# Reordered first projection group, later key weights, halved normalising and row means through DRAM in a fused attention and gate kernel

## Chip, cores and metric

The kernel runs on all 8 NeuronCores of one Trainium2 chip. Each core computes 1,024 of 8,192 rows; no core talks to another. The metric is the device time in microseconds (us) of the slowest core. The engines are TensorE (PE, with its weight loads as PEld), VectorE (DVE), ScalarE (ACT), GpSimd (POOL) and SyncE (SP).

## What is computed

With xn = layernorm(x) (rows of 2,048, no scale or shift), the reference is

```
q, k, v = xn Wq^T, xn Wk^T, xn Wv^T          (16 heads of 128)
p = softmax(30 tanh(q k^T / sqrt(128) / 30))  over j <= i, i - j < 1024
s = (p v) Wo^T
alpha_o = mean over i of |W[o, i]|;  bw = sign(W) * alpha
g = silu(xn bw^T + bias)
y = x + s * g
```

Weights are 2048 x 2048. A core loads its own 1,024 rows and the 1,024 before them (a slab of 16 x tiles of 128 rows), as the window needs both.

## The kernel before

**x tiles.** `prog_sync` issues 16 loads of 128 rows (1 MB each) into a ring of 6 buffers (L173); x tiles 0 to 7 are the own rows, 8 to 15 those before. For each, DVE takes the statistics (L549, L552, L554), POOL makes the reciprocal root (L230) and the shift (L232) and writes the normalised bf16 tile `xn_tm` in one instruction (L237), PE transposes it in 16 pieces into PSUM (L327), and ACT copies the two halves to `xn_fm` (L483). POOL runs this loop in order and issues the weight loads from inside it: `load(w_v(0))` ahead of the loop, `load(w_k(0))` after x tile 1, `load(w_q(0))` after x tile 7, the next group's after 12 and 14 (L221). A weight load reads 2 MB of f32 and writes 1 MB of bf16 into a ring of five.

**Projection group 0.** Twenty PSUM tiles, T0 to T19, are worked on by PE in a written-out order (`block0`, `follow0`): for each block of four x tiles two V tiles (L345, 32 matmuls of 256 columns, two x tiles each), then two K tiles (L335, 16 matmuls of 512 columns, four x tiles each). T0 and T1 are the V tiles of block 0, T2 and T3 its K tiles, T4 to T7 the same of block 1, T8 to T11 the Q tiles (L354), T12 to T19 blocks 2 and 3. After T0 come the transposes of x tiles 2 and 3, after T1 that of 4, and so on, one for each PSUM tile up to x tile 15 after T12. A V tile first waits until ACT has copied the x tiles it reads (`xev`). ACT empties each PSUM tile (L508, L511, L515) and after it copies the x tiles that PE transposed behind that tile. Matmuls on zeros (`idle_run`, L310) fill the time ahead of T0. Wk must have landed at T2, Wq at T8.

**Groups 1 to 7.** In each of the 20 steps PE does one PSUM tile of the next group's projections and a piece of the attention of the group before (scores L374, L377, values L389); ACT does tanh and exp (L492, L498), DVE empties PSUM and masks and normalises.

**Row means.** Rows of W come through `nat` in 32 loads from SP (`nat_load`, L179); DVE sums |w| in groups 1 to 7 (`abs_rows`). Alpha has to stand along the free dimension on all partitions. So DVE spreads four columns of sums over the diagonal (`diagonals`, L572), PE multiplies that by a matrix of 1/2048 in f32 (L449), and DVE copies the result to `alpha_b` (L657), once for each of the four column blocks `ob`.

**Gate stage.** 36 PSUM tiles: for each `ob` the alpha tile and eight tiles of xn times sign(W) (L457). The remaining attention (group 7, 18 pieces) goes with the first 20 of the 36. DVE multiplies by alpha (L671), POOL adds the bias (L278), ACT takes tanh (L531), DVE forms z (L649). DVE also makes the signs of the next block after tiles 3 and 6 of each block (`signs`, L579), on which the first tile of that block waits (L452). After this stage come 32 output tiles (L470).

Of the kernel before, what the change touches and what calls it, by code (L numbers as in the profile page):

```python
# [7 lines left out]
F32 = mybir.dt.float32  # L8
# [22 lines left out]
    "ident_ld", "const_ld", "half_set", "idle_set", "act_set", "x_st", "x_mv", "x_rstd", "x_nmr", "xn_done", "xtr_mm", "xev",  # L31
    "ones_set", "proj_mm", "ev_act", "ev_dve", "s_mm", "tanh_done", "exp_done", "mask_done",
    "pv_mm", "rc_done", "norm_done", "o_tr", "abs_row", "abs_sum", "diag_set", "sgn_done", "bias_half", "u_done",
    "th_done", "z_done", "out_done", 
)
SEM_RINGS = {"x_ld": NXB, "w_ld": NW, "bias_ld": 4, "nat_ld": 1, "xr_ld": NXR, "y_st": NY}


def build_nc():
# [8 lines left out]
    wfr = nc.dram_tensor("wfr", [D, D], F32, kind="ExternalInput").ap()  # L48
    biasb = nc.dram_tensor("biasb", [128, D], F32, kind="ExternalInput").ap()
# [3 lines left out]
    meanh = nc.dram_tensor("meanh", [128, 128], F32, kind="ExternalInput").ap()  # L53
# [13 lines left out]
    meanm = nc.alloc_sbuf_tensor("meanm", [128, 128], F32)  # L67
# [19 lines left out]
    diag = nc.alloc_sbuf_tensor_at("diag", [128, 4, 128], F32, offset=at(k_fm[0]) + 6144)  # L87
# [24 lines left out]
    def T_ffn(ob, i):  # L112
        return 160 + 9 * ob + i

    def T_out(n):
        return 196 + n
# [52 lines left out]
    def prog_sync(e):  # L169
        for t in range(16):  # L170
            if t >= NXB:
                e.wait_ge(S["xn_done"], t - NXB + 1)
# [36 lines left out]
        for n in range(32):  # L209
            ob, tc = n // 8, n % 8  # L210
            e.wait_ge(S["out_done"], n + 1)
            e.dma_start(out=y[tc * 128:tc * 128 + 128, ob * 512:ob * 512 + 512],
                        in_=out_st[n % NY][:]).then_inc(R["y_st"][n % NY], 16)
            if n + NXR < 32:
                xr_load(n + NXR)
        for i in range(NY):
            e.wait_ge(R["y_st"][i], 16 * ((32 - i + NY - 1) // NY))

    def prog_gpsimd(e):
# [8 lines left out]
        for t in range(16):  # L228
# [44 lines left out]
        for ob in range(4):  # L273
            e.wait_ge(S["bias_half"], ob + 1)
            for tc in range(8):
                n = 8 * ob + tc
                e.wait_ge(S["ev_dve"], T_ffn(ob, 1 + tc) - 19)
# [6 lines left out]
            e.wait_ge(S["proj_mm"], T_ffn(ob, 8) + 1)  # L284
# [18 lines left out]
    def prog_tensor(e):  # L303
# [102 lines left out]
        idle_run(16)  # L406
        x_transpose(1)
        idle_run(4)
        for T in range(20):
            if T == 0:  # L410
                e.wait_ge(R["w_ld"][w_v(0) % NW], w_val(w_v(0)))
            if T == 2:
# [3 lines left out]
            a, i = block0(T)  # L416
            if a is None:
                q_tile(0, T, i % 2, i // 2)
            elif i < 2:
# [23 lines left out]
        e.wait_ge(S["const_ld"], 16 * 3)  # L443
        for ob in range(4):
            T = T_ffn(ob, 0)
            bank_free(T)
            e.wait_ge(S["diag_set"], ob + 1)
            for j in range(4):
                m = e.matmul(pr_ps[:, T % 2, j * 128:j * 128 + 128], meanm[:], diag[:, j], start=True, stop=True)  # L449
            m.then_inc(S["proj_mm"], 1)  # L450
            attention(7, 9 * ob)
            e.wait_ge(S["sgn_done"], 2 * (ob + 1))  # L452
            for tc in range(8):
                T = T_ffn(ob, 1 + tc)
# [5 lines left out]
                attention(7, 9 * ob + 1 + tc)  # L460
# [13 lines left out]
    def prog_scalar(e):  # L474
# [28 lines left out]
        for T in range(20):  # L503
            e.wait_ge(S["proj_mm"], T + 1)
            a, i = block0(T)
            if a is None:
                oc, qb = i % 2, i // 2
                e.copy(q_fm[0][:, oc, qb * 512:qb * 512 + 512], pr_ps[:, T % 2]).then_inc(S["ev_act"], 1)  # L508
            elif i < 2:
                j = 2 * ((a + 2) % 4) + i  # L510
# [22 lines left out]
        for ob in range(4):  # L533
            for i in range(9):

                if i >= 2:
                    gate(8 * ob + i - 2)
                elif i == 0 and ob >= 1:
                    gate(8 * ob - 1)
                if 9 * ob + i < 18:  # L540
                    group(7, 9 * ob + i)
        gate(31)

    def prog_vector(e):
        e.memset(q_fm[0][:, 0, 0:512], 0.0).then_inc(S["idle_set"], 1)
        for t in range(16):
# [12 lines left out]
        e.wait_ge(S["xn_done"], 16)  # L559
# [9 lines left out]

        def diagonals(ob):  # L570
            for j in range(4):
                m = e.tensor_scalar(diag[:, j], ident[:], asum[:, 0, 4 * ob + j:4 * ob + j + 1], None, ALU.mult)  # L572
            m.then_inc(S["diag_set"], 1)
# [40 lines left out]
        for g in range(1, NG):  # L614
            p = g % 2
            for t in range(20):
# [13 lines left out]
                if g == 7 and t == 18:  # L630
                    e.wait_ge(S["abs_sum"], 1)

                    e.wait_ge(S["s_mm"], 18 * 7)
                    diagonals(0)
# [17 lines left out]
        for ob in range(4):  # L652
            T = T_ffn(ob, 0)
            e.wait_ge(S["proj_mm"], T + 1)
            if ob >= 1:
                e.wait_ge(S["ev_dve"], T - 20)
# [48 lines left out]
def _prep_in_maps(L0_attn_x, L0_attn_Wq, L0_attn_Wk, L0_attn_Wv, L0_attn_Wo,  # L705
# [19 lines left out]
    meanm = np.full((128, 128), 1.0 / 2048.0, dtype=np.float32)  # L725
# [13 lines left out]
    "wfr": wfr, "biasb": biasb, "vcol": vc, "trih": tri, "identh": ident, "meanh": meanm,  # L739
# [10 lines left out]
```

## Time and profile before

| | us |
|---|---|
| median of 3 runs (lowest, highest) | 964.73 (963.43, 965.52) |
| the profiled execution's own time | 963.08 |
| its span, slowest core (core 6) | 961.5 |
| spans of all cores | 959.3 to 961.5 |
| PE busy | 937.8 |
| DVE, ACT, POOL busy | 352.6, 355.0, 117.7 |

The span runs from the first to the last instruction of a core; 1.6 us lie around it in the profiled execution. PE is busy 98% of the span, by the modelled ends of its matmuls, and that includes the matmuls on zeros at the start.

### The profile page before, as it was taken

The page shows a single profiled execution, that of the slowest core. Times are in us where ns is not written, and L with a number is a line of the kernel's source. Part 1 is how long each engine was busy: PE and PEld are TensorE (multiplying, and loading weights), DVE is VectorE, ACT ScalarE, POOL GpSimd, SP SyncE. Part 2 cuts the span into 40 slices and gives each one's busy share as a digit, 9 for nine tenths or more (in the row PEclk, how much of TensorE's full clock was granted, in tenths as well). Part 3 has the DMA queues.
Part 4 walks back from the last instruction along what each step waited for, and adds up shares of the span by engine and source line. Part 5 has one row for each costly group of instructions (what it writes and reads, how often), then busy time and mean ns, then how long its engine had stood idle before and what let it go on. Part 6 is the DMA issues. An engine that isn't in the chain of part 4 may idle for free.

```text
span 961.5 us, 16307 instructions; the slowest of 8 cores (959.3 to 961.5 us)
## 1 busy us (share of the span) xinstructions
PE 937.8 (98%) x6384; PEld 577.9 (60%) x6492; DVE 352.6 (37%) x750; ACT 355.0 (37%) x374; POOL 117.7 (12%) x129
## 2 busy tenths in 40 slices
PE   7899999999999999999999999999999999999998
PEld 3566548755864785586578558656855554444443
DVE  3662023233332322333233333333335575443333
ACT  2355154534434443444444244435436651100000
POOL 4473000000000000000000000000003344420000
PEclk9799999999999999999999999999999999999999
DMA  9996084352334325143441615333042517559972
GB/s 236 301 292 131 1 153 78 59 107 50 73 72 94 73 51 121 49 73 72 94 72 34 118 49 93 72 77 68 6 83 56 94 24 163 88 96 225 226 210 77
DMA packets 40523, 98.75 MB, mean 103 GB/s; under 512 B 20224, under 2 KB 20480, under 8 KB 33280
## 3 DMA queue, kind: packets, MB, share of 16 engines
q0 software_dynamic: 5760, 41.95, 27.0%
q1 hardware_dynamic: 34112, 55.59, 21.0%
q8 instruction: 53, 0.87, 0.4%
q10 hardware_dynamic: 576, 0.17, 0.1%
q14 instruction: 22, 0.18, 0.1%
HBM read 127.05 MB, written 8.39 MB: 141 GB/s over the span
## 4 chain that ended last, share of the span: by engine, by line
PE 94%; DMA 2%; issue 1%; DVE 1%; ACT 1%; POOL 0%; SPq 0%; DVEq 0%; ACTq 0%; POOLq 0%
PE pr_ps L345 23%; PE pr_ps L335 23%; PE pr_ps L354 11%; PE pr_ps L470 11%; PE pr_ps L457 11%; PE o_ps L389 7%; PE s_ps L374 5%; DMA xbuf<-xs 2%; PE s_ps L377 1%; PE s_ps L327 1%; ACT xn_fm L483 0%; PE pr_ps L449 0%; DVE stats L549 0%; POOL xn_tm L237 0%; DVE om L685 0%
## 5 line engine op out<-in xcount | busy, mean ns | idle before, releaser
L492 ACT ACTIVATE s_ps<-s_ps 128x1024 f32<-128x1024 f32 x144 | 145.2, 1008 | 346.6 <-PE s_ps L374 193.9
L345 PE MATMUL pr_ps<-wring,xn_fm 128*128 128x256 bf16 x2048 | 238.4, 276 | 6.8 <-ACT xn_fm L483 3.6
L335 PE MATMUL pr_ps<-xn_fm,wring 128*128 128x512 bf16 x992 | 227.5, 379 | 1.7
L345 PEld LDWEIGHTS pr_ps<-wring,xn_fm 128*128 128x128 bf16 x2048 | 201.8, 99 | 39.4 <-issue 7.5
L335 PEld LDWEIGHTS pr_ps<-xn_fm,wring 128*128 128x128 bf16 x1024 | 99.2, 98 | 111.6
L498 ACT ACTIVATE ebuf<-s_ps 128x1024 bf16<-128x1024 f32 x144 | 147.5, 1025 | 21.2 <-ACT s_ps L492 0.8
L354 PE MATMUL pr_ps<-xn_fm,wring 128*128 128x512 bf16 x496 | 113.4, 379 | 0.8
L457 PE MATMUL pr_ps<-wring,xn_fm 128*128 128x512 bf16 x498 | 112.4, 379 | 0.9
L470 PE MATMUL pr_ps<-wring,o_fm 128*128 128x512 bf16 x501 | 110.1, 379 | 0.6
L621 DVE CAST k_fm<-pr_ps 128x512 bf16<-128x512 f32 x56 | 38.7, 692 | 181.3 <-PE pr_ps L335 181.3
L624 DVE CAST v_aug<-pr_ps 128x512 bf16<-128x512 f32 x56 | 38.7, 692 | 144.9 <-PE pr_ps L345 144.9
L470 PEld LDWEIGHTS pr_ps<-wring,o_fm 128*128 128x128 bf16 x512 | 50.1, 98 | 60.4
L457 PEld LDWEIGHTS pr_ps<-wring,xn_fm 128*128 128x128 bf16 x512 | 49.7, 98 | 58.1 <-issue 0.3
L354 PEld LDWEIGHTS pr_ps<-xn_fm,wring 128*128 128x128 bf16 x512 | 49.6, 98 | 57.8
L374 PE MATMUL s_ps<-q_fm,k_fm 128*128 128x512 bf16 (+3 forms) x254 | 72.9, 339 | 1.4
L389 PEld LDWEIGHTS o_ps<-v_aug,ebuf 128*128 128x128 bf16 x1152 | 67.9, 97 | 7.6 <-issue 1.4
L389 PE MATMUL o_ps<-v_aug,ebuf 128*128 128x129 bf16 x1152 | 70.6, 219 | 1.1 <-DVE ebuf L594 0.7
L549 DVE BATCH_NORM_STATS2 stats<-xbuf 128x6 f32<-128x512 f32 x64 | 39.6, 681 | 26.9 <-DMA xbuf<-xs 26.8
L685 DVE TENSOR_TENSOR om<-pr_ps,xn_fm 128x512 f32<-128x512 f32 x32 | 22.1, 692 | 60.5 <-PE pr_ps L470 60.5
L628 DVE CAST q_fm<-pr_ps 128x512 bf16<-128x512 f32 x28 | 19.4, 692 | 66.2 <-PE pr_ps L354 66.2
L278 POOL TENSOR_TENSOR ubuf<-ubuf,bias_sb 128x512 f32<-128x512 f32 x24 | 36.3, 1512 | 56.5 <-DVE ubuf L671 54.6
L671 DVE TENSOR_TENSOR ubuf<-pr_ps,alpha_b 128x512 f32<-128x512 f32 x32 | 22.1, 691 | 51.9 <-PE pr_ps L457 51.6
(48 smaller groups left out, 457.1 us busy)
## 6 DMA issues: line engine op xcount, KB each, us to landing
xbuf<-xs SPq DMA_DIRECT2D x16, 1024.0 KB, 17.2
nat<-wfr SPq DMA_DIRECT2D x32, 512.0 KB, 6.8
wring<-wv POOLq DMA_DIRECT2D x8, 1024.0 KB, 10.7
wring<-wk POOLq DMA_DIRECT2D x8, 1024.0 KB, 11.0
wring<-wq POOLq DMA_DIRECT2D x8, 1024.0 KB, 11.7
wring<-wf POOLq DMA_DIRECT2D x8, 1024.0 KB, 10.4
wring<-wo POOLq DMA_DIRECT2D x8, 1024.0 KB, 14.5
xr<-xs SPq DMA_DIRECT2D x32, 256.0 KB, 11.6
```

The lines of the kernel that those rows point to most:

```text
L335: m = e.matmul(pr_ps[:, T % 2], w[:, dk, oc * 128:oc * 128 + 128], xn_fm[:, dk, nb * 512:nb * 512 + 512], start=(dk == 0), stop=(dk == 15))
L345: m = e.matmul(pr_ps[:, T % 2, c * 256:c * 256 + 256], xn_fm[:, dk, rows:rows + 128], w[:, dk], start=(dk == 0), stop=(dk == 15))
L354: m = e.matmul(pr_ps[:, T % 2], w[:, dk, oc * 128:oc * 128 + 128], xn_fm[:, dk, 1024 + nb * 512:1024 + nb * 512 + 512], start=(dk == 0), s ...
L374: m = e.matmul(bank[:, 0:cut], k_fm[p][:, h, (kc + s) * 128:(kc + s + 1) * 128], q_fm[p][:, h, q0:q0 + cut], start=True, stop=True)
L389: m = e.matmul(o_ps[:, j, 0:129], ebuf[:, 9 * qB + slot_of(c), j * 128:j * 128 + 128], v_aug[p][:, 4 * qB + c, h, 0:129], start=(c == j), ...
L457: m = e.matmul(pr_ps[:, T % 2], xn_fm[:, dk, 1024 + tc * 128:1024 + tc * 128 + 128], w_half(w_f(ob, dk // 8))[:, dk % 8], start=(dk == 0), ...
L470: m = e.matmul(pr_ps[:, T % 2], o_fm[:, dk, tc * 128:tc * 128 + 128], w_half(w_o(ob, dk // 8))[:, dk % 8], start=(dk == 0), stop=(dk == 15))
L492: e.activation(s_ps[:, b:b + 2], s_ps[:, b:b + 2], AF.Tanh, scale=float(SCALE / CAP)).then_inc(S["tanh_done"], 1)
L498: e.activation(ebuf[:, 2 * k:2 * k + 2], s_ps[:, b:b + 2], AF.Exp, scale=float(CAP)).then_inc(S["exp_done"], 1)
L549: m = e.bn_stats(stats[:, t % 2, 6 * c:6 * c + 6], xbuf[t % NXB][:, 512 * c:512 * c + 512])
L621: m = e.tensor_copy(k_fm[p][:, oc, nb * 512:nb * 512 + 512], pr_ps[:, T % 2])
L624: m = e.tensor_copy(v_aug[p][:, 2 * j:2 * j + 2, :, 0:128], pr_ps[:, T % 2].rearrange("p (c h d) -> p c h d", c=2, h=2))
```

## The change

In group 0 the four V tiles of the own rows come first (T0 to T3), then their four K tiles (T4 to T7), the Q tiles (T8 to T11), and then the other rows as before. T0, T1 and T2 are each followed by two transposes, with three matmuls on zeros ahead of each; T3 to T10 by one. Wk is asked for after x tile 5 instead of 1, Wq after 8 instead of 7. The shift is now the negated mean, made by DVE, and POOL normalises in two halves, (x - mean) * rstd, each of which signals; a transpose waits for its half. The alpha tiles, the diagonals and the matrix of 1/2048 are gone: the row sums are laid out so that partition p holds rows 16p to 16p+15, DVE scales them, SP writes them to a DRAM buffer (128 x 16) and reads each block of 512 back onto all partitions, into four buffers. The gate stage has 32 PSUM tiles, and its attention pieces follow the first 20 of them.

```diff
     def T_ffn(ob, i):
-        return 160 + 9 * ob + i
+        return 160 + 8 * ob + i
...
-    def block0(T):
-        if 8 <= T < 12:
-            return None, T - 8
-        return ((T if T < 8 else T - 4) // 4), T % 4
+    def tile0(T):
+        if T < 4:
+            return "v", T // 2, T % 2
+        if T < 8:
+            return "k", (T - 4) // 2, T % 2
+        if T < 12:
+            return "q", (T - 8) // 2, T % 2
+        return ("v" if T % 4 < 2 else "k"), 2 + (T - 12) // 4, T % 2
...
     def follow0(T):
-        if T == 0:
-            return (2, 3)
-        return (T + 3,) if T <= 12 else ()
+        if T < 3:
+            return (2 * T + 2, 2 * T + 3)
+        return (T + 5,) if T <= 10 else ()
...
+        def alpha_load(ob):
+            row = means[32 * ob:32 * ob + 32].rearrange("p b -> (p b)")
+            e.dma_start(out=alpha[ob][:], in_=row.partition_broadcast(128)).then_inc(R["alpha_ld"][ob], 16)
...
-            e.dma_start(out=nat[:], in_=wfr[(k // 2) * 128:(k // 2) * 128 + 128,
-                                           (k % 2) * 1024:(k % 2) * 1024 + 1024]).then_inc(R["nat_ld"][0], 16)
+            e.dma_start(out=nat[:], in_=wfr.rearrange("(p b) d -> b p d", b=16)[
+                k // 2, :, (k % 2) * 1024:(k % 2) * 1024 + 1024]).then_inc(R["nat_ld"][0], 16)
...
+            if U == 26:
+                e.wait_ge(S["mean_set"], 1)
+                e.dma_start(out=means, in_=asum[:, 1]).then_inc(S["mean_st"], 16)
+                e.wait_ge(S["mean_st"], 16)
+                alpha_load(0)
             if U == 27:
+                for ob in range(1, 4):
+                    alpha_load(ob)
...
-            e.tensor_scalar(mv[:, t, 4:5], mv[:, t, 0:1], mv[:, t, 3:4], -1.0, ALU.mult, ALU.mult).then_inc(
-                S["x_nmr"], 1)
-            e.wait_ge(S["x_nmr"], t + 1)
...
-            e.tensor_scalar(xn_tm[:, t % NXT], xbuf[t % NXB][:], mv[:, t, 3:4], mv[:, t, 4:5],
-                            ALU.mult, ALU.add).then_inc(S["xn_done"], 1)
-            if t == 1:
+            for half in range(2):
+                c = slice(1024 * half, 1024 * half + 1024)
+                e.tensor_scalar(xn_tm[:, t % NXT, c], xbuf[t % NXB][:, c], mv[:, t, 4:5], mv[:, t, 3:4],
+                                ALU.add, ALU.mult).then_inc(S["xn_done"], 1)
+            if t == 5:
                 load(w_k(0), wk[0])
-            if t == 7:
+            if t == 8:
                 load(w_q(0), wq[0])
...
-        idle_run(16)
+        idle_run(14)
...
             for t in follow0(T):
+                if T < 3:
+                    idle_run(3)
                 x_transpose(t)
...
         for ob in range(4):
-            T = T_ffn(ob, 0)
-            bank_free(T)
-            e.wait_ge(S["diag_set"], ob + 1)
-            for j in range(4):
-                m = e.matmul(pr_ps[:, T % 2, j * 128:j * 128 + 128], meanm[:], diag[:, j], start=True, stop=True)
-            m.then_inc(S["proj_mm"], 1)
-            attention(7, 9 * ob)
             e.wait_ge(S["sgn_done"], 2 * (ob + 1))
...
+            e.tensor_scalar(mv[:, t, 4:5], mv[:, t, 0:1], -1.0, None, ALU.mult)
...
-            e.tensor_copy(alpha_b[:], pr_ps[:, T % 2]).then_inc(S["ev_dve"], 1)
...
-            if ob < 3:
-                diagonals(ob + 1)
+            e.wait_ge(R["alpha_ld"][ob], 16)
```

## Rows read from the trace of the kernel before

**Rows 1.** Spans and mean granted clock of cores 5 and 6.
```profile
core 5: 960.5 us, clock 0.996
core 6: 961.5 us, clock 0.994
```
**Rows 2.** Waits of PE over the whole span, core 6: total, times, longest.
```profile
PE s_ps L327 <- POOL xn_tm L237: 3.9, 2, 2.9
PE pr_ps L345 <- ACT xn_fm L483: 3.6, 2, 1.9
PE pr_ps L345 <- DMA wring<-wv: 3.2, 1, 3.2
PE o_ps L389 <- DVE ebuf L594: 0.7, 1, 0.7
```
**Rows 3.** Timeline of PE in group 0, core 6: start, duration, instruction, idle before.
```profile
23.97 5.32 PE L345 MATMUL pr_ps<-wring,xn_fm 128*128 128x256 bf16 x32 [3.20 <-DMA wring<-wv]
29.12 1.06 PE L327 MATMUL s_ps<-ident,xn_tm 128*128 128x128 bf16 x16
33.07 1.05 PE L327 MATMUL s_ps<-ident,xn_tm 128*128 128x128 bf16 x16 [2.89 <-POOL xn_tm L237]
35.84 6.53 PE L345 MATMUL pr_ps<-wring,xn_fm 128*128 128x256 bf16 x32 [1.72 <-ACT xn_fm L483]
42.21 1.06 PE L327 MATMUL s_ps<-ident,xn_tm 128*128 128x128 bf16 x16
...
55.29 1.06 PE L327 MATMUL s_ps<-ident,xn_tm 128*128 128x128 bf16 x16
58.22 3.65 PE L345 MATMUL pr_ps<-wring,xn_fm 128*128 128x256 bf16 x32 [1.87 <-ACT xn_fm L483]
...
88.68 3.66 PE L345 MATMUL pr_ps<-wring,xn_fm 128*128 128x256 bf16 x32
...
93.06 3.66 PE L345 MATMUL pr_ps<-wring,xn_fm 128*128 128x256 bf16 x32
```
**Rows 4.** Busy time by engine, PEclk, DMA share and GB/s, 36 to 39 us, core 6.
```profile
36.00:39.00 3.00, 3.00 (x16) 2.13 (x15) 2.51 (x6) 0.00 (x0) 1.31 (x3) 0.50 1.02 322
```
**Rows 5.** Timeline of ACT behind T4, core 6.
```profile
55.54 0.59 ACT L511 CAST v_aug<-pr_ps 128x512 bf16<-128x512 f32 x1 [1.97 <-PE pr_ps L345]
56.03 1.93 ACT L483 COPY xn_fm<-s_ps 128x1024 bf16<-128x1024 bf16 x2
```
**Rows 6.** Timeline of PE, core 5: T0, transposes, T5, first scores of group 1's steps.
```profile
25.48 6.57 PE L345 MATMUL pr_ps<-wring,xn_fm 128*128 128x256 bf16 x32 [3.64 <-DMA wring<-wv]
31.88 1.95 PE L327 MATMUL s_ps<-ident,xn_tm 128*128 128x128 bf16 x32
...
56.69 3.65 PE L345 MATMUL pr_ps<-wring,xn_fm 128*128 128x256 bf16 x32 [1.87 <-ACT xn_fm L483]
...
119.28 0.22 PE L374 MATMUL s_ps<-q_fm,k_fm 128*128 128x128 bf16 x1
```
**Rows 7.** Timeline of DVE and POOL, core 6: x tile 3's statistics and normalising.
```profile
26.36 2.47 DVE L549 BATCH_NORM_STATS2 stats<-xbuf 128x6 f32<-128x512 f32 x4 [6.65 <-DMA xbuf<-xs]
...
30.77 2.05 POOL L237 TENSOR_SCALAR xn_tm<-xbuf,mv 128x2048 bf16<-128x2048 f32 x1 [0.17 <-POOL mv L232]
```
**Rows 8.** DMA issues of the first 60 us, core 6: KB, us to landing.
```profile
wring<-wk POOLq DMA_DIRECT2D x1, 1024.0 KB, 16.5
wring<-wq POOLq DMA_DIRECT2D x1, 1024.0 KB, 15.5
nat<-wfr SPq DMA_DIRECT2D x1, 512.0 KB, 27.4
```
**Rows 9.** The chain that ended last, in order of time, core 6: start, us, alpha tiles 0 and 3.
```profile
715.06 0.95 PE pr_ps L449 x8
...
817.57 0.89 PE pr_ps L449 x8
```
**Rows 10.** Timeline of DVE ahead of column block 3, core 6: the signs.
```profile
815.50 2.29 DVE L579 TENSOR_SCALAR wring<-wring 128x4096 bf16<-128x4096 bf16 x1
```

More of the change, by code:

```diff
@@ L48, in build_nc @@
     wfr = nc.dram_tensor("wfr", [D, D], F32, kind="ExternalInput").ap()
+    means = nc.dram_tensor("means", [128, 16], F32, kind="Internal").ap()
     biasb = nc.dram_tensor("biasb", [128, D], F32, kind="ExternalInput").ap()
@@ L86, in build_nc @@
     bias_sb = nc.alloc_sbuf_tensor_at("bias_sb", [128, 3, 512], F32, offset=at(k_fm[0]))
-    diag = nc.alloc_sbuf_tensor_at("diag", [128, 4, 128], F32, offset=at(k_fm[0]) + 6144)
+    alpha_at = [at(alpha_b), at(k_fm[0]) + 6144, at(q_fm[0]), at(q_fm[0]) + 2048]
+    alpha = [nc.alloc_sbuf_tensor_at(f"alpha{i}", [128, 512], F32, offset=alpha_at[i]) for i in range(4)]
     ubuf = nc.alloc_sbuf_tensor_at("ubuf", [128, 2, 512], F32, offset=at(v_aug[0]))
@@ L282, in prog_gpsimd @@
                         S["bias_half"], 1)
-            e.wait_ge(S["proj_mm"], T_ffn(ob, 8) + 1)
+            e.wait_ge(S["proj_mm"], T_ffn(ob, 7) + 1)
             if ob == 0:
@@ L321, in x_transpose @@
         def x_transpose(t):
-            e.wait_ge(S["xn_done"], t + 1)
             if t >= 2:
@@ L325, in x_transpose @@
             for half in range(2):
+                e.wait_ge(S["xn_done"], 2 * t + half + 1)
                 for dk in range(8 * half, 8 * half + 8):
@@ L411, in prog_tensor @@
                 e.wait_ge(R["w_ld"][w_v(0) % NW], w_val(w_v(0)))
-            if T == 2:
+            if T == 4:
                 e.wait_ge(R["w_ld"][w_k(0) % NW], w_val(w_k(0)))
@@ L415, in prog_tensor @@
                 e.wait_ge(R["w_ld"][w_q(0) % NW], w_val(w_q(0)))
[L416 to L419, printed above, removed]
+            kind, a, i = tile0(T)
+            if kind == "q":
+                q_tile(0, T, i, a)
+            elif kind == "v":
                 e.wait_ge(S["xev"], 8 * a + 4 * i + 4)
@@ L423, in prog_tensor @@
             else:
-                k_tile(0, T, i - 2, (a + 2) % 4)
+                k_tile(0, T, i, (a + 2) % 4)
             for t in follow0(T):
+                if T < 3:
+                    idle_run(3)
                 x_transpose(t)
@@ L459, in prog_tensor @@
                 m.then_inc(S["proj_mm"], 1)
-                attention(7, 9 * ob + 1 + tc)
+                attention(7, 8 * ob + tc)
         e.wait_ge(S["o_tr"], 16 * 32)
@@ L504, in prog_scalar @@
             e.wait_ge(S["proj_mm"], T + 1)
[L505 to L510, printed above, removed]
+            kind, a, i = tile0(T)
+            nb = (a + 2) % 4
+            if kind == "q":
+                e.copy(q_fm[0][:, i, a * 512:a * 512 + 512], pr_ps[:, T % 2]).then_inc(S["ev_act"], 1)
+            elif kind == "v":
+                j = 2 * nb + i
                 e.copy(v_aug[0][:, 2 * j:2 * j + 2, :, 0:128],
@@ L513, in prog_scalar @@
             else:
-                nb = (a + 2) % 4
-                e.copy(k_fm[0][:, i - 2, nb * 512:nb * 512 + 512], pr_ps[:, T % 2]).then_inc(S["ev_act"], 1)
+                e.copy(k_fm[0][:, i, nb * 512:nb * 512 + 512], pr_ps[:, T % 2]).then_inc(S["ev_act"], 1)
             for t in follow0(T):
@@ L533, in prog_scalar @@
         for ob in range(4):
[L534 to L541, printed above, removed]
+            for i in range(8):
+                if 8 * ob + i >= 1:
+                    gate(8 * ob + i - 1)
+                if 8 * ob + i < 18:
+                    group(7, 8 * ob + i)
         gate(31)
@@ L553, in prog_vector @@
             e.wait_ge(S["x_st"], 2 * t + 2)
+            e.tensor_scalar(mv[:, t, 4:5], mv[:, t, 0:1], -1.0, None, ALU.mult)
             e.tensor_scalar(mv[:, t, 5:6], mv[:, t, 1:2], EPS, None, ALU.add).then_inc(S["x_mv"], 1)
-        e.wait_ge(S["const_ld"], 16 * 3)
+        e.wait_ge(S["const_ld"], 16 * 2)
         for h in range(2):
             e.tensor_copy(v_aug[0][:, :, h, 128:129], vcol_sb[:])
-        e.wait_ge(S["xn_done"], 16)
+        e.wait_ge(S["xn_done"], 32)
         for h in range(2):
@@ L568, in abs_rows @@
                             apply_absolute_value=True).then_inc(S["abs_row"], 1)
[L570 to L573, printed above, removed]
         def signs(ob, half):
@@ L629, in prog_vector @@
                 m.then_inc(S["ev_dve"], 1)
[L630 to L634, printed above, removed]
                 attention(g - 1, t)
@@ L643, in prog_vector @@
                         e.tensor_tensor(asum[:, 0], asum[:, 0], asum[:, 1], ALU.add).then_inc(S["abs_sum"], 1)
+                        e.wait_ge(S["abs_sum"], 1)
+                        e.tensor_scalar(asum[:, 1], asum[:, 0], 1.0 / D, 0.0, ALU.mult, ALU.add).then_inc(
+                            S["mean_set"], 1)
                     elif t in (10, 11):
@@ L652, in prog_vector @@
         for ob in range(4):
[L653 to L656, printed above, removed]
-            e.tensor_copy(alpha_b[:], pr_ps[:, T % 2]).then_inc(S["ev_dve"], 1)
-            if ob >= 1:
-                gate(8 * ob - 1)
-            attention(7, 9 * ob)
-            if ob < 3:
-                diagonals(ob + 1)
+            e.wait_ge(R["alpha_ld"][ob], 16)
             for tc in range(8):
                 n = 8 * ob + tc
-                T = T_ffn(ob, 1 + tc)
+                T = T_ffn(ob, tc)
                 e.wait_ge(S["proj_mm"], T + 1)
-                if tc == 0:
-                    e.wait_ge(S["ev_dve"], T - 20)
                 if n >= 2:
                     e.wait_ge(S["z_done"], n - 1)
-                e.tensor_tensor(ubuf[:, n % 2], pr_ps[:, T % 2], alpha_b[:], ALU.mult).then_inc(S["ev_dve"], 1)
-                attention(7, 9 * ob + 1 + tc)
-                if tc >= 1:
+                e.tensor_tensor(ubuf[:, n % 2], pr_ps[:, T % 2], alpha[ob][:], ALU.mult).then_inc(S["ev_dve"], 1)
+                attention(7, 8 * ob + tc)
+                if n >= 1:
                     gate(n - 1)
@@ L724, in _prep_in_maps @@
     ident = np.eye(128, dtype=ml_dtypes.bfloat16)
-    meanm = np.full((128, 128), 1.0 / 2048.0, dtype=np.float32)
     in_maps = []
```

20 lines of the change are left out of this document (8 added, 12 removed).

## The prediction

> **What bounds the kernel now.** I read the cores first: all eight lie within 2.2 us and at nearly full clock, core 6 the slowest, core 5 1.0 us shorter [rows 1]. The chain that ended last runs almost only through PE, so time is won only by giving PE less to do or by closing its gaps. The waits of PE say where gaps are: the opening, with 3.9 us for normalised x tiles, 3.6 us for ACT's copies, 3.2 us for Wv, and one later wait of 0.7 us for DVE's masks [rows 2]. All else between the first score and the last matmul is dense. So two stages are to be priced: group 0, and the alpha tiles with that one wait.
>
> The timeline of group 0 shows how the opening goes in core 6 [rows 3]. T0 starts at 23.97 when Wv is there, takes 5.15 us to the next transposes at 29.12 at a lowered clock, the transposes of x tile 3 wait for POOL, and T1 starts at 35.84, 1.72 us after them. T1 takes 6.37 us (42.21 less 35.84) because the granted clock has fallen: it is 0.50, thus 1.2 GHz, from 36 to 39 us [rows 4], behind two idle stretches of 2.89 and 1.72 us. From 42.21 on PE has one more gap, 1.87 us ahead of T5 at 58.22. Full-clock steps: a transposed x tile costs under 1 us, a V tile and a transposition together 4.38 us (88.68 to 93.06); with 3.49 for a V tile, 0.89 is the transposition.
>
> **The opening, step by step.** In the new order each of T0, T1, T2 is followed by 3 zero matmuls, a transposition, 3 zero matmuls, a transposition, and then a V tile that may not start before ACT has copied both x tiles. PE has 2 x (0.65 + 0.89) = 3.1 us of this (0.65 is 3/16 of a 3.49 us tile). ACT has more. Behind T4 its own rows show the pattern: PSUM copy 0.25 us after the tile's end (55.29), x copies from 56.03, 0.74 us after it, 1.93 us for one x tile, and T5 begins 0.26 us after they end [rows 3, 5]. With 0.5 us more ahead of the first transposition's half the first pair of copies begins at 1.25 us; two pairs end at about 5.05; the next V tile starts 5.3 us after the end of the one before. POOL is not the bound here: x tile 3 takes 6.5 us from the start of its statistics to its normalised end (26.36 to 32.82) [rows 7], less 0.4 for the shift that POOL no longer makes. Without Wk in the way x tiles 3 to 7 land about 3.1 us apart from some 24 us on (an estimate: in rows of the DVE timeline that is the spacing where no weights are in flight), so tiles 3 and 5 are ready at about 30 and 37 us, before PE asks at 31 and 40.
>
> Sum from the end of T0, called E: T1 at +5.3, T2 at +5.3 + 3.49 + 5.3 = +14.1, T3 at +22.9, its end at +26.4, the transposition of x tile 8, T4 at +27.3. Seven steps T4 to T10 with a transposition each, 4.36 us (estimate between V and K tiles), 30.5; then T11 to T19 and the first tile of group 1, ten of 3.47, 34.7. The first scores come at E + 92.5. Before, they come 62.6 us after T5 starts (core 5: 56.69 to 119.28) [rows 6].
>
> In core 6, E is 29.12: scores at 121.6 against 58.22 + 62.6 = 120.8, a **loss of 0.8 us**. In core 5, T0 ran at the low clock for its whole length and E is 31.88: scores at 124.4 against 119.28, a **loss of 5.1 us** [rows 6]. The old order forgives a late T0, since it then waits for x tiles anyway; the new one is a chain of PE and ACT from E on and forgives nothing. It gains the lowered clock of T1 and the gap ahead of T5, and pays 5.3 - 1.8 = 3.5 us twice more for double copies.
>
> Halving on POOL is costed at nothing: two halves cost between 2.05 us in all and 2.05 more at worst for nobody who is late, because ACT is the later one. If that cover goes, the lower price is 0 and the upper 2 us for each of tiles 3, 5 and 7. The added negation on DVE is a one-column instruction beside statistics of 2.47 us [rows 7].
>
> **Weights.** Wk is asked for behind x tile 5, at about 37 us. The two weight loads of the opening that are listed took 16.5 and 15.5 us to land [rows 8]; so Wk is there at 52 to 54 us and T4 asks at 29.12 + 27.3 = 56.4 in core 6, 59.1 in core 5. No wait, with 3 us to spare. Wq is behind Wk in POOL's queue: about 63 us, T8 asks after 73. x tile 11 is the tightest of the rest: with all three weight blocks ahead of it, each worth some 7 us of the shared queues, it lands near 63 and is normalised by 69, when PE asks for it; I take 0, at most 0.5 us. The Trainium skill (DMA: Bandwidth & Descriptors, Anatomy of one DMA) fits a transfer of this queue as 2.0 us plus its bytes at 436 GB/s, 4.4 us for a block of 1 MB as an estimate, and by that Wk would be there at 41 us. The rows say more than three times as much, as the loads share the engines with x tiles, and I go by them; the sum is the same by both, and only the chance of the last rival hangs on it.
>
> **The gate stage.** The four alpha tiles go: 0.95 + 3 x 0.89 = 3.6 us of PE on the path [rows 9]. The 0.7 us wait for the masks goes too, since two full tiles now stand between the last scores and the values that need the masks, where a short alpha tile and a full one stood [rows 2]. What is late next: the signs of the next block. For block 3 DVE works on them from 815.50 for 2.29 us, to 817.79 [rows 10]; PE ended the tile before at 817.57 and spent 0.89 us on alpha [rows 9]. Without alpha it waits 0.35 us with the semaphore. For block 1, where normalising an attention piece stands ahead of the signs, I estimate 0.2 us, for block 2 nothing. Net **gain 3.6 + 0.7 - 0.55 = 3.8 us**. The copies and diagonals that DVE loses were beside PE. On SP the means take a write, its landing and one load at step 15 of group 7, and three more loads at step 19. Queued behind them are the transposing loads of attention output and the bias loads, each wanted 15 us or more later; alpha 0 has five steps of some 3.9 us. If writing and reading took up to 27.4 us, the longest landing in the rows [rows 8], DVE would keep two PSUM tiles and PE would lose some 6 us; lower bound 0, and I take 0, as nothing crowds the queues there. The strided reads of W keep their size.
>
> **Sum.** Core 6: 961.5 + 0.8 - 3.8 = 958.5. Core 5: 960.5 + 5.1 - 3.8 = 961.8, now the slowest; the same working puts all others lower. That is 0.3 us over the span of the profiled execution, whose own time, 963.08, is 1.65 under the median of the three. On the median, **965.0 us**. About 0.2%, 1.9 us, is what a measurement can tell from no change: faster is below 962.8, slower above 966.7.
>
> **Rivals.** *Early T0.* If Wv lands a little sooner without Wk behind it in the queue, or T0 keeps its clock, E falls in the slow cores. At full clock core 5's T0 takes 3.5 and not 6.4 us: 958.9, and 1 us less wait makes 957.9. Times 962.1 to 961.1; I name 961.4. For it: E now sets the whole opening. Against it: Wk was asked for 9 us after Wv and stood behind it, and the zero matmuls ahead of T0 get fewer, so PE idles longer before it.
>
> *A fallen clock in the new gaps.* Three gaps of about 2.2 us stand ahead of T1, T2 and T3. The gap of 1.87 ahead of T5 cost no clock [rows 3]; 2.89 and 1.72 with one transposition between cost T1 2.9 us. The zero matmuls speak against it. It decides if it strikes the core with the latest T0 once: 965.0 + 2.9 = 967.9, slower.
>
> *Wk late.* T4 waits if Wk lands after 59 us in core 5, thus if it takes over 22 us. At 27.4 us as the row loads took [rows 8] that is 64.4 and a wait of 5 us: 970.
>
> *The change doesn't do what it says.* x tile 3 may come no sooner, if Wv alone slows it: then its transposition at 33.07 costs core 6 1.6 us, but core 5 asks for it only at 34, and the time stays 965.
>
> **Chances.** The sum, 0.42 (its own range 963.4 to 966.6, with the fourth rival in it); early T0, 0.30; fallen clock, 0.23; Wk late, 0.05. Faster 0.30, same 0.42, slower 0.28. The range reaches over early T0 and one fallen clock, with half a microsecond for core to core scatter at either end: 960.5 to 968.5.
>
> **What would show it.** Right, if the new timeline has T1, T2 and T3 about 8.8 us apart, each behind a gap of 2.2 us put down to ACT's copies; if T4 starts 27.3 us after T0 ends with no wait for Wk; if there are 32 gate tiles without L449 and a wait of 0.3 to 0.4 us for signs ahead of blocks 1 or 3. The price of T0 shows between cores: spans must rise with the end of T0, one for one. It is wrong if T1 to T3 stand closer than 8 us, if PEclk falls in them, or if DVE waits for an alpha load.

## The result and the profile after

The changed kernel takes 968.42 us (median of 7 runs) against 964.64 us before: a ratio of 1.0038, 95% interval 1.0027 to 1.005. It is **slower by 3.7 us**, about twice what a measurement can tell from no change. The prediction's likeliest case had said 965.0 and no change, and slower had a chance of 0.28; the time lies inside the range by 0.1 us. Two of the 7 runs, 1118.1 and 1090.9 us, had one die at a granted clock of 0.84 to 0.89, and ratios and intervals here leave such runs out.

The spans of the cores rose from 959.3 to 961.5 us to 962.5 to 965.4 us, all of them. Core 7 is now the slowest. This is the view of cores after, to be held beside [rows 1]:

```profile
core 5: 963.5 us, clock 0.992
core 7: 965.4 us, clock 0.992
```

Both cores have a lower mean clock than the 0.994 to 0.996 of before. The waits of PE over the whole span, core 7, answer to [rows 2]:

```profile
PE pr_ps L362 <- ACT xn_fm L495: 6.2, 3, 2.1
PE pr_ps L362 <- DMA wring<-wv: 5.5, 1, 5.5
PE s_ps L344 <- POOL xn_tm L254: 2.5, 2, 1.9
PE o_ps L327 <- DVE q_fm L553: 1.9, 1, 1.9
PE pr_ps L469 <- DVE wring L583: 0.5, 1, 0.5
```

The reader is to see three gaps of 2.1 us where there were two, no wait for Wk, no wait for masks (0.7 us before), and a new one of 0.5 us for signs. The timeline of PE in group 0, core 7, shows T0 to T4, for comparison with [rows 3]. L362 is a V tile, L344 a transposition, L327 the zero matmuls, L352 a K tile:

```profile
27.40 5.57 PE L362 MATMUL pr_ps<-wring,xn_fm 128*128 128x256 bf16 x32 [5.48 <-DMA wring<-wv]
32.80 0.81 PE L327 MATMUL o_ps<-q_fm 128*128 128x512 bf16 x3
33.45 1.06 PE L344 MATMUL s_ps<-ident,xn_tm 128*128 128x128 bf16 x16
34.34 0.81 PE L327 MATMUL o_ps<-q_fm 128*128 128x512 bf16 x3
34.99 1.06 PE L344 MATMUL s_ps<-ident,xn_tm 128*128 128x128 bf16 x16
38.06 5.32 PE L362 MATMUL pr_ps<-wring,xn_fm 128*128 128x256 bf16 x32 [2.01 <-ACT xn_fm L495]
43.22 0.81 PE L327 MATMUL o_ps<-q_fm 128*128 128x512 bf16 x3
...
48.58 3.65 PE L362 MATMUL pr_ps<-wring,xn_fm 128*128 128x256 bf16 x32 [2.12 <-ACT xn_fm L495]
52.06 0.81 PE L327 MATMUL o_ps<-q_fm 128*128 128x512 bf16 x3
...
57.42 5.32 PE L362 MATMUL pr_ps<-wring,xn_fm 128*128 128x256 bf16 x32 [2.12 <-ACT xn_fm L495]
62.58 1.06 PE L344 MATMUL s_ps<-ident,xn_tm 128*128 128x128 bf16 x16
63.48 3.62 PE L352 MATMUL pr_ps<-xn_fm,wring 128*128 128x512 bf16 x16
```

T1 and T3 take 5.16 us from start to the next start (38.06 to 43.22, 57.42 to 62.58), T2 takes 3.48 (48.58 to 52.06). Each of the slow ones costs 1.67 us. The busy times by stretch, core 7, with the granted clock third from the end, give the reason:

```profile
39.00:41.00 2.00, 2.00 (x11) 1.44 (x10) 2.00 (x4) 0.00 (x0) 1.73 (x4) 0.50 1.00 336
49.00:51.00 2.00, 2.00 (x21) 1.79 (x19) 0.70 (x4) 0.00 (x0) 1.61 (x4) 1.00 1.03 209
59.00:61.00 2.00, 2.00 (x11) 1.40 (x10) 0.00 (x0) 0.00 (x0) 1.66 (x2) 0.50 0.99 225
```

In T1 and T3 the clock is at 0.50, 1.2 GHz, and in 2 us 11 matmuls are done; in T2 it is at 2.4 GHz and 21 are done. Over the eight cores 19 of the 24 tiles T1 to T3 ran slow. The ACT timeline of core 7 behind T1, beside [rows 5], shows what PE waits for:

```profile
43.47 0.59 ACT L523 CAST v_aug<-pr_ps 128x512 bf16<-128x512 f32 x1 [5.56 <-PE pr_ps L362]
44.56 3.76 ACT L495 COPY xn_fm<-s_ps 128x1024 bf16<-128x1024 bf16 x4 [0.51 <-PE s_ps L344]
```

The copies of two x tiles start 1.34 us after T1's end at 43.22 and end 5.10 us after it. The sum had 1.25 and 5.05.

The first scores of core 7 (the first L391 in its PE timeline) show what the opening lost, the rest of the span what the gate stage won:

```profile
128.59 0.22 PE L391 MATMUL s_ps<-q_fm,k_fm 128*128 128x128 bf16 x1
```

In core 7 they came at 119.74 us before and come at 128.59 now: 8.85 us later. Behind them the span had 960.4 - 119.74 = 840.7 us and has 965.4 - 128.59 = 836.8: 3.9 us less. In core 5 they moved from 119.28 [rows 6] to 126.61, 7.3 us, and the rest shrank by 4.3 us. Over the eight cores the median of the rest fell by 4.1 us, from 840.7 to 836.6. The difference between what the opening lost and what the rest won is the longer span: 5.0 us in core 7.

### The profile page after: what moved, and what is told of

The parts are those of the page before. It is cut to its first block, busy times and chain, and to the rows that moved or that the text cites. A ratio compares the mean times of both kernels' runs of the same rounds, so it can differ in the third digit from the quotient of the medians.

```text
span 965.4 us, 16369 instructions; the slowest of 8 cores (962.5 to 965.4 us)
## 1 busy us (share of the span) xinstructions
PE 943.9 (98%) x6476; PEld 575.8 (60%) x6476; DVE 345.8 (36%) x747; ACT 355.3 (37%) x374; POOL 118.0 (12%) x129
## 4 chain that ended last, share of the span: by engine, by line
PE 95%; DMA 3%; issue 1%; ACT 1%; DVE 0%; DVEq 0%; ACTq 0%; POOLq 0%
PE pr_ps L362 24%; PE pr_ps L352 23%; PE pr_ps L482 11%; PE pr_ps L371 11%; PE pr_ps L469 11%; PE o_ps L406 7%; PE s_ps L391 5%; DMA wring<-wv 2%; PE s_ps L394 1%; DMA xbuf<-xs 1%; PE s_ps L344 1%; ACT xn_fm L495 1%; DVE wring L583 0%; PE o_ps L327 0%; DVE om L676 0%
## 5 line engine op out<-in xcount | busy, mean ns | idle before, releaser
L362 PE MATMUL pr_ps<-wring,xn_fm 128*128 128x256 bf16 x2048 | 238.9, 276 | 11.7 <-ACT xn_fm L495 6.2
L352 PE MATMUL pr_ps<-xn_fm,wring 128*128 128x512 bf16 x1024 | 231.0, 379 | 0.0
L362 PEld LDWEIGHTS pr_ps<-wring,xn_fm 128*128 128x128 bf16 x2048 | 202.0, 99 | 45.3 <-issue 12.6
L352 PEld LDWEIGHTS pr_ps<-xn_fm,wring 128*128 128x128 bf16 x1024 | 99.2, 98 | 111.7
L371 PE MATMUL pr_ps<-xn_fm,wring 128*128 128x512 bf16 x512 | 114.6, 379 | 0.0
L391 PE MATMUL s_ps<-q_fm,k_fm 128*128 128x512 bf16 (+3 forms) x288 | 80.7, 344 | 0.0
L662 DVE TENSOR_TENSOR ubuf<-pr_ps,alpha 128x512 f32<-128x512 f32 x32 | 22.1, 691 | 59.0 <-PE pr_ps L469 58.9
## 6 DMA issues: line engine op xcount, KB each, us to landing
wring<-wv POOLq DMA_DIRECT2D x8, 1024.0 KB, 10.5
```

What stands on the lines that cost most here:

```text
L352: m = e.matmul(pr_ps[:, T % 2], w[:, dk, oc * 128:oc * 128 + 128], xn_fm[:, dk, nb * 512:nb * 512 + 512], start=(dk == 0), stop=(dk == 15))
L362: m = e.matmul(pr_ps[:, T % 2, c * 256:c * 256 + 256], xn_fm[:, dk, rows:rows + 128], w[:, dk], start=(dk == 0), stop=(dk == 15))
L371: m = e.matmul(pr_ps[:, T % 2], w[:, dk, oc * 128:oc * 128 + 128], xn_fm[:, dk, 1024 + nb * 512:1024 + nb * 512 + 512], start=(dk == 0), s ...
L391: m = e.matmul(bank[:, 0:cut], k_fm[p][:, h, (kc + s) * 128:(kc + s + 1) * 128], q_fm[p][:, h, q0:q0 + cut], start=True, stop=True)
```

## The experiments

All ratios are to the kernel before, measured beside it on the same chip; its medians were 963.9, 963.3 and 963.9 us. "V tile slow" means over 4.9 us in the timeline, where 3.65 is full clock.

**e1_old_opening: which half loses.**

```diff
-        if T < 4:
-            return "v", T // 2, T % 2
...
+        if 8 <= T < 12:
+            return "q", (T - 8) // 2, T % 2
+        a = (T if T < 8 else T - 4) // 4
+        return ("v" if T % 4 < 2 else "k"), a, T % 2
...
-        if T < 3:
-            return (2 * T + 2, 2 * T + 3)
-        return (T + 5,) if T <= 10 else ()
+        if T == 0:
+            return (2, 3)
+        return (T + 3,) if T <= 12 else ()
```

with the loads, the zero matmuls and the single normalising instruction of before.

> The changed kernel with the opening of the kernel before: its order of tiles, 16 zero matmuls and none between transpositions, Wk behind x tile 1, Wq behind 7, each x tile normalised in one instruction (the negated mean stays on DVE). The means through DRAM stay. Theory 1, that the opening loses and the gate stage gains: the stretch from the first scores to the end is 4.1 to 4.3 us shorter than before, so about 960.4 us against 964.6 before, and the first scores come at 119 to 121 us. Theory 2, that the means through DRAM or the strided row loads cost something that cancels the alpha tiles: 963 or more.

Measured: 959.5 us, 0.9954 (0.994 to 0.9967). First scores at 118.7 to 121.3 us, as before. In its slowest core, 4, the rest is 958.0 - 121.34 = 836.7 us. So theory 1 stands: the means through DRAM alone are worth 4.4 us, and the new opening costs the 0.0084 between e1 and the change, 8 us. The only PE wait behind 100 us is the one for signs:

```profile
PE pr_ps L462 <- DVE wring L576: 0.5, 1, 0.5
```

**e2_fill: is it the gaps that bring the clock down.**

```diff
                     idle_run(3)
                 x_transpose(t)
+            if T < 3:
+                idle_run(9)
```

> The changed kernel with nine more zero matmuls (about 1.95 us at full clock) behind the second transposition after T0, T1 and T2, in the gap in which PE waits for ACT's copies. Theory A, that the clock falls because of those gaps: T1, T2 and T3 take 3.5 us each from start to next start, not 5.16, the spacing of T1 to T3 is 8.8 us, and the time falls by 3.3 to 5 us, to about 964.5. Theory B, that the clock falls whatever stands in the gap, from T0's long wait or from load on the chip: T1 to T3 stay at 5.16 in most cores and the time stays at 968.4, or rises a little if the zero matmuls run at the low clock and end after ACT.

Measured: 963.3 us, 0.9992 (0.9982 to 1.0001), 4.4 us (0.0046) less than the changed kernel by doing more work. All 24 tiles T1 to T3 took 3.65 us. The PE timeline of core 4:

```profile
35.77 2.11 PE L327 MATMUL o_ps<-q_fm 128*128 128x512 bf16 x9
37.94 3.65 PE L362 MATMUL pr_ps<-wring,xn_fm 128*128 128x256 bf16 x32
...
46.80 3.65 PE L362 MATMUL pr_ps<-wring,xn_fm 128*128 128x256 bf16 x32 [0.18 <-issue]
...
55.65 3.65 PE L362 MATMUL pr_ps<-wring,xn_fm 128*128 128x256 bf16 x32 [0.18 <-issue]
```

The spacing is 8.86 and 8.85 us, which is the prediction's 8.8. Its first scores came at 122.6 to 125.2 us. Theory A holds; the fallen clock is worth the difference.

**e3_split: is the gap itself needed.** A V tile's first 16 matmuls read one x tile, the other 16 the next.

```diff
-                e.wait_ge(S["xev"], 8 * a + 4 * i + 4)
...
             for c in range(2):
                 rows = (2 * j + c) * 128
+                if xev is not None:
+                    e.wait_ge(S["xev"], xev + 2 * c + 2)
```

(xev is 8 * a + 4 * i in group 0.)

> The changed kernel, but a V tile of group 0 waits for the copies of its first x tile ahead of its first 16 matmuls and for those of its second ahead of the other 16, not for both at the start. Theory A, that PE waits for ACT's copies with work at hand and that this gap brings the clock down: the gap of 2.1 us shrinks to some 0.3 and another of 0.2 in the middle, the spacing of T1 to T3 falls from 10.5 to about 7.1 us, and the time to about 958.5. Theory B, that ACT's chain alone sets the spacing and the clock falls anyway: the spacing stays over 8 us, the time over 964.

Measured: 962.5 us, 0.9984 (0.9976 to 0.9993). Theory A was right on the gap and on the clock of T1 to T3, and wrong on the time. Timeline of PE in core 0:

```profile
33.42 3.74 PE L364 MATMUL pr_ps<-wring,xn_fm 128*128 128x256 bf16 x32 [0.17 <-ACT xn_fm L496]
...
40.42 3.74 PE L364 MATMUL pr_ps<-wring,xn_fm 128*128 128x256 bf16 x32 [0.17 <-ACT xn_fm L496]
...
47.42 3.74 PE L364 MATMUL pr_ps<-wring,xn_fm 128*128 128x256 bf16 x32 [0.17 <-ACT xn_fm L496]
...
54.17 3.40 PE L352 MATMUL pr_ps<-xn_fm,wring 128*128 128x512 bf16 x15 [2.12 <-DMA wring<-wk]
...
68.66 0.61 PE L344 MATMUL s_ps<-ident,xn_tm 128*128 128x128 bf16 x8 [2.40 <-POOL xn_tm L254]
```

The spacing is 7.0 us. But T4 now waits 2.1 us for Wk, and the transposition of an x tile at 68.66 us waits 2.4 us for POOL. In core 0 T4 starts 8.9 us sooner than in the changed kernel (63.09 there), in spite of that wait, and the first scores come 4.2 us sooner (124.05 against 128.21). Behind the wait for POOL, T7 ran at the low clock:

```profile
70.28 5.30 PE L352 MATMUL pr_ps<-xn_fm,wring 128*128 128x512 bf16 x16
```

So it was in five of the eight cores, those that waited 1.8 us or more for POOL there. The x tile is number 11, the one that the prediction called the tightest and had normalised by 69 us. The late loads stood behind the gaps all along.

**e4_wk_early: what the later Wk is worth.** `t == 5` and `t == 8` back to 1 and 7.

> The changed kernel with Wk asked for behind x tile 1 and Wq behind 7 again. Theory A, that from T0 on the opening is a chain of PE and ACT only: x tiles 3 and 5 come 2 to 7 us later, PE waits for x tile 3 or 4 in some cores, at most 2 us, and the time is 968 to 970. Theory B, that Wk behind Wv is what delays T0, so that asking for it later is worth something by itself: T0 starts 1 us or more later than in the changed kernel and the time is 970 or more. Theory C, that the late Wk is what costs: 966 or less.

Measured: 968.3 us, 1.0046 (1.0033 to 1.0058). That cannot be told from the change. x tiles do come later. In core 1 the transposition of x tile 5 waits 1.6 us for POOL (0.57 us of it between its halves), and the gap for ACT gets shorter by 0.8 us:

```profile
43.38 0.61 PE L344 MATMUL s_ps<-ident,xn_tm 128*128 128x128 bf16 x8 [1.06 <-POOL xn_tm L254]
44.55 0.61 PE L344 MATMUL s_ps<-ident,xn_tm 128*128 128x128 bf16 x8 [0.57 <-POOL xn_tm L254]
46.51 3.65 PE L362 MATMUL pr_ps<-wring,xn_fm 128*128 128x256 bf16 x32 [1.35 <-ACT xn_fm L495]
```

So T2 starts 11.7 us behind T1 there, 1.2 us more than the 10.5 us behind a slow tile in the changed kernel. But such waits come in cores whose T0 ended early (29.5 us in core 1). The two longest cores, 0 and 7, have the latest T0, ending at 32.7 and 32.4 us, and wait for no x tile behind it; they set the time.

T0 starts at 24.3 and 26.6 us in cores 1 and 0, where the changed kernel has 25.9 and 24.9: Wk behind Wv is not what delays T0.

**e5_old_split: the same split in the old order.** e1 with e3's edit.

> e1_old_opening (old opening, means through DRAM) with the wait of a V tile split, as in e3_split. Theory A, that in the old order PE is the bound from T2 on and its gap of 1.87 us ahead of T5 is pure loss: that gap goes but for 0.3 us, T4 to T5 as before otherwise, and the time falls by 1.5 us against e1, to about 958.0. Theory B, that x tiles are the bound there too: a wait for POOL's x tiles takes the gap's place later, and the time stays at 959.5.

Measured: 958.5 us, 0.994 (0.9927 to 0.9953). That is 0.0014, 1.3 us, under e1, which the intervals alone don't part. The timeline of PE in core 5 shows the gap ahead of T5 gone, and the slow T2 that replaces a slow T1 in part of the cores:

```profile
40.61 1.28 PE L339 MATMUL s_ps<-ident,xn_tm 128*128 128x128 bf16 x16 [2.29 <-POOL xn_tm L249]
41.69 5.11 PE L347 MATMUL pr_ps<-xn_fm,wring 128*128 128x512 bf16 x16
47.53 3.62 PE L347 MATMUL pr_ps<-xn_fm,wring 128*128 128x512 bf16 x16
51.87 3.66 PE L359 MATMUL pr_ps<-wring,xn_fm 128*128 128x256 bf16 x32
56.26 3.83 PE L359 MATMUL pr_ps<-wring,xn_fm 128*128 128x256 bf16 x32
```

First scores come at 117.1 to 119.0 us, in e1 at 118.7 to 121.3. Theory A, with the size it named.

**e6_fill_t0 and e7_old_split_t0: does the order forgive a late T0.** Both get 20 zero matmuls instead of 4 behind x tile 1.

```diff
         x_transpose(1)
-        idle_run(4)
+        idle_run(20)
```

> e2_fill (new order, gaps behind T0 to T2 filled) with 20 zero matmuls instead of 4 ahead of T0, 3.5 us more at full clock. Theory A, that the new order is a chain from the end of T0 and the lowered clock of T0 comes from the 3 to 5 us wait ahead of it: T0 takes 3.65 us in all cores and the time falls by what T0 gives, 1.7 to 2.9 us, against e2, to about 961. Theory B, that something behind T0 has slack: T0 is faster and the time stays at 963.3.

> e5_old_split with the same 20 zero matmuls ahead of T0. Theory A, that the old order forgives a late T0 because it waits for x tiles 3 and 4 anyway: T0 takes 3.65 us, PE waits that much longer for x tile 3 and 4, and the time is within 1 us of e5_old_split. Theory B, that it is one chain as in the new order: 1.7 to 2.9 us less than e5.

T0 took 3.65 us in 7 of 8 cores of e6 and in all 8 of e7. In the new order this showed: 962.1 us, 0.9984 (0.9975 to 0.9993), 0.8 us by the ratios (1.2 by the medians) under e2, and first scores at 120.2 to 123.5 us against 122.6 to 125.2. The slowest core, 2, is the one whose T0 stayed slow, behind a gap that the zeros did not reach over. Its PE timeline:

```profile
25.86 5.32 PE L362 MATMUL pr_ps<-wring,xn_fm 128*128 128x256 bf16 x32 [2.73 <-DMA wring<-wv]
```

That is less than the 1.7 to 2.9 us expected; the sign is theory A's and the size is not settled. In the old order no gain can be told: e7 took 958.0 us, 0.9942 (0.9929 to 0.9954), where e5 had 958.5 us and 0.9940. PE waits longer for the x tiles, and behind these waits the clock falls about as often: T1 is slow in five cores of e7 (4.58 to 5.12 us) and T2 in two, where in e5 T2 is in six and T1 in none. In core 0 of e7 T0 is done at full clock, then x tile 3 is late and T1 slow:

```profile
24.86 3.65 PE L359 MATMUL pr_ps<-wring,xn_fm 128*128 128x256 bf16 x32 [0.21 <-DMA wring<-wv]
33.59 1.36 PE L339 MATMUL s_ps<-ident,xn_tm 128*128 128x128 bf16 x16 [4.18 <-POOL xn_tm L249]
34.74 5.05 PE L359 MATMUL pr_ps<-wring,xn_fm 128*128 128x256 bf16 x32
```

**e8_whole: is the halving off the path.** One instruction with an increment of 2 in place of the loop over halves.

> The changed kernel with each x tile normalised by one POOL instruction again, all else of the change kept. Theory A, that halving is off the path as forecast: 968.4 again, within 1 us. Theory B, that the longer POOL time of the halves (2.37 us against 2.05 for a tile) delays x tiles that PE waits for: up to 2 us less. Theory C, that the halves bring the transpositions forward: up to 1 us more.

Measured: 967.5 us, 1.0036 (1.0023 to 1.0049): no difference that can be told. The two halves take 2.37 us on POOL against 2.05 [rows 7], and in the changed kernel PE waits for POOL only ahead of T0, where Wv comes later anyway.

**e9_new_late_x, e11_late_x_wk5, e10_signs_early: can the new order win.** The base is e3 with one normalising instruction, 20 zero matmuls ahead of T0, and

```diff
-        return (T + 5,) if T <= 10 else ()
+        return (T + 3,) if 5 <= T <= 12 else ()
```

e9 asks for Wk behind x tile 3, e11 behind 5, e10 is e9 with `signs` at tiles 2 and 5.

> The changed kernel with the split wait, 20 zero matmuls ahead of T0, one normalising instruction per x tile, Wk asked for behind x tile 3, and x tiles 8 to 15 transposed behind T5 to T12 as in the old order, not behind T3 to T10. Theory A, that the new order's V-first part is worth something once its gaps are gone and the later x tiles are no longer asked for two PSUM tiles sooner: T0 to T4 take 7.0 us a piece, T5 starts near 53.6 us against 55 to 56 in e5_old_split, no wait for x tiles 8 to 15, and the time is 955.5 to 956.5. Theory B, that x tiles 5 to 7 come too late beside Wk: waits for POOL ahead of them and 958 or more, no better than e5_old_split.

> e9_new_late_x with Wk asked for behind x tile 5, as the change has it. Theory A: Wk lands at 53 to 54 us, T4 would start at 50, so PE waits 3 to 4 us for it, and the time is 2 to 4 us over e9. Theory B, that the x tiles gain what Wk loses: within 1 us of e9.

> e9_new_late_x with the signs of the next column block made after its tiles 2 and 5, not 3 and 6. Theory A, that the 0.47 us wait for signs ahead of block 3 is the price of the missing alpha tile: it goes and the time falls by 0.4 to 0.5 us. Theory B, that DVE meets another late piece (a bias addition or a mask) there: no wait less than 0.3 us goes, the time stays.

Measured: e9 958.8 us, 0.9947 (0.9934 to 0.996); e11 961.1 us, 0.9969 (0.9957 to 0.998); e10 958.4 us, 0.9946 (0.9934 to 0.9958). e9 missed its 955.5 to 956.5: T1 to T3 stand 7.0 us apart at full clock, but T8 waits for Wq, here in core 6:

```profile
46.93 3.74 PE L362 MATMUL pr_ps<-wring,xn_fm 128*128 128x256 bf16 x32 [0.17 <-ACT xn_fm L494]
...
70.69 3.61 PE L371 MATMUL pr_ps<-xn_fm,wring 128*128 128x512 bf16 x16 [3.53 <-DMA wring<-wq]
```

Neither theory had named Wq. e11 confirms theory A on Wk, with up to 4.7 us of wait in its slowest core. In e10 the 0.5 us wait for signs is gone from the waits of PE behind 100 us in all eight cores. The time fell by only 0.1 us by the ratios, but the traces show the price: from the first scores to the end the cores of e10 take 835.9 to 836.4 us and those of e9 836.5 to 837.4, with 0.6 us between the medians. Its first scores came no sooner, at 117.2 to 120.8 us against 117.2 to 120.2; that part varies between executions by more than the wait.

**e12_no_zeros: what the three zero matmuls do.** `idle_run(3)` ahead of the transpositions taken out.

> The changed kernel without the three zero matmuls ahead of each of the six transpositions behind T0, T1 and T2. Theory A, that they only delay ACT's copies and do not keep the clock up: the gap ahead of each V tile grows to 2.9 us, the clock falls in T1, T2 and T3 of all cores, the spacing is 10.0 us against 10.5, and the time is 1 to 1.5 us less, 967. Theory B, that they hold the clock in part: more low-clock tiles than now (the changed kernel has 18 of 24), and 969 or more.

The changed kernel has 19 slow tiles of 24, not the 18 of the expectation. Measured: 965.7 us, 1.0013 (1.0004 to 1.0023), 2.4 us less than the change by the ratios, more than the 1 to 1.5 us of theory A. The PE timeline of core 5:

```profile
38.26 5.32 PE L362 MATMUL pr_ps<-wring,xn_fm 128*128 128x256 bf16 x32 [2.70 <-ACT xn_fm L493]
...
48.17 5.32 PE L362 MATMUL pr_ps<-wring,xn_fm 128*128 128x256 bf16 x32 [2.81 <-ACT xn_fm L493]
...
58.08 3.65 PE L362 MATMUL pr_ps<-wring,xn_fm 128*128 128x256 bf16 x32 [2.81 <-ACT xn_fm L493]
```

The spacing is 9.9 us against 10.5, three times 0.6 less, and 18 of 24 tiles are slow against 19. So the zero matmuls as placed kept no clock and delayed ACT. Zero matmuls put into the gap, as in e2, saved 4.4 us against the change.

e5, e7, e9 and e10 all beat the kernel before and the changed one, at 958.0 to 958.8 us; their intervals overlap. So no run here shows the new order to be better than the old one with the same split wait.

## Why the prediction went as it did

**The gate stage: right.** 3.8 us was the net gain; 3.9 us was measured in core 7, 4.3 in core 5, 4.4 in e1's time. The median over all cores was 4.1 us. The alpha tiles and the wait for masks went. The wait for signs came ahead of block 3 alone, 0.47 us where 0.35 was worked out. The one ahead of block 1 (0.2 us) did not come; with this the sum is 3.6 + 0.7 - 0.5. The means took 5.8 us to be written, and the alpha loads 9.2 us (median) to land. SP issued the first at 714.57 us, and no wait of DVE for it was seen, as forecast.

**The chain of the opening: the terms other than the clock came out.** From the end of T0 the first scores were to come 92.5 us later. In core 7 T0 ends at 32.80; the sum gives 125.3, the trace 128.59, and the difference is two slow tiles of 1.67 us. The same holds in every core: the first scores stand 95.8 us behind the end of T0 where two tiles were slow and 97.5 us where three were. So the times follow T0's end one for one, as forecast, once the slow tiles are counted. x tiles 3 and 5 were normalised by 31.2 and 39.1 us in core 7, 1 to 2 us later than forecast and still before PE asked. T4 started with no wait for Wk, which took 15.2 us to land. By the formula of the Trainium skill (DMA: Bandwidth & Descriptors, Anatomy of one DMA) it would have been 4.4 us, an estimate; this case's trace does not agree, with x tiles on the same 16 DMA engines.

**The clock: the step that failed.** The prediction wrote that the gap of 1.87 us ahead of T5 had cost no clock and that "the zero matmuls speak against it", and gave a fallen clock 0.23, once, in one core, for 2.9 us. It fell in two or three of the three gaps in every core, for 1.67 us each: 3.3 to 5.0 us. The prediction should have read its own rows further. In the trace of before T1 was slow in five cores of eight, behind gaps of 1.45 to 2.9 us; the new gaps, 2.0 to 2.1 us, lie in that range. e2 shows that the gaps are the cause, e12 that the three zero matmuls ahead of each transposition kept no clock. The rival had the mechanism right and its size wrong twice: 2.9 us for a fall that cost 1.67, and one fall where two or three came. The two errors nearly cancel (2.9 against 3.3 us in core 7). That its 967.9 lies near the 968.4 measured, and that the range built on it still holds the time, is luck.

**T0: partly foreseen.** The prediction named fewer zero matmuls as a reason for a longer wait ahead of T0. All eight cores ran T0 at the low clock, in 5.02 us or more, where two had been at full clock before. That the fewer zero matmuls did this is not shown: with the 16 of before, T0 was slow in all eight cores of e1 and in seven of e5. The rival of an early T0 did not occur. "The new order forgives nothing" has the sign of e6 behind it, at 0.8 to 1.2 us; that the old order forgives a late T0 is what e7 shows.

**Halving and Wk: right.** Both cost nothing and gave nothing (e8, e4). The reason in the text, that ACT is later than POOL, holds only while the gaps are there: in e3 PE waits for POOL and for Wk, in e11 for Wk. In e4 x tiles are late in some cores already, but not in the longest ones.

## What to carry to other kernels

Before an order is changed so that one engine does two pieces and another waits for both, work out the gap and ask what it does to the clock; three gaps of 2 us cost here 6.2 us in waiting and 3.3 to 5.0 us in clock. Split the wait to what the first matmuls read before reordering anything: in the new order this gave 5.2 us by the ratios (e3). And when zero matmuls are to hold the clock, put them where PE is idle, behind the last work it can do, not ahead of work that another engine waits for.

## What the runs showed of the hardware

The same gap does not always cost the clock. Gaps of 2.01 to 2.12 us behind 6.5 us of work or more brought it down in 19 of 24 cases, gaps of 2.70 and 2.81 us in 18 of 24 (e12), the gap of 1.86 to 1.91 us ahead of T5 in none of the 16 cores of the kernel before and e1, and 0.2 us or less in none (T1 to T3 of e2 and e3). The length of a gap alone does not tell them apart. Single gaps of 2.10 to 3.53 us for a weight block, ahead of T4 in e3 and e11 and of T8 in e9 and e10, behind 15 us or more of PE's work with no gap over 0.3 us, left the clock up in 10 of 13 cases; the one of 4.66 us did not. In e3 gaps of 1.8 to 3.3 us for x tile 11 with another of 0.45 to 0.57 us close behind brought T7 down in 5 of 5 cases. Gaps that come again after a few us of work were the dear ones here; why is not shown. The Trainium skill (TensorE: Matmul & The Clock Gate, The HAM clock gate) says that the window over which the gate watches the engine is free-running, so that the point of a switch varies. The trace agrees as far as it goes: cores with the same gap of 2.12 us differ (T2 slow in core 6, full in core 7). Matmuls on zeros in the gaps held the clock in 24 of 24 tiles (e2).

A weight load beside x tiles took 15.2 to 16.7 us in the opening of the changed kernel (core 7), and while Wk and Wq ran the queues moved 209 and 225 GB/s. At 39 to 41 us, with Wk just asked for and only x tiles moving, they moved 336 GB/s (the stretches above). Packets, MB and share of the 16 DMA engines by queue, 49 to 51 us, core 7, weights first and x tiles second:

```profile
q0 software_dynamic: 28, 0.23, 72.1%
q1 hardware_dynamic: 31, 0.19, 31.2%
```

A megabyte of weights took about twice the engine time of a megabyte of x tiles. A weight load reads 2 MB for the 1 MB it writes, which would fit; no run here tests it. So three weight blocks take more time than their 1 MB each, and each reordering that closed PE's gaps met a late load next.
